# Products of pairs that read their base tile from SBUF, and a scaled stream with three PSUM banks

**Trace summary.** One profiled execution on the slowest core, in us unless ns is written; L12 is line 12 of the kernel. 1 busy time (PEld: TensorE's weight loads), 2 busy tenths in 40 slices (PEclk: granted clock), 3 DMA queues, 4 the chain that ended last, 5 costly groups with the idle time before them and its releaser, 6 DMA issues.

```text
span 1751.9 us, 32809 instructions
## 1 busy us (share of the span) xinstructions
PE 1655.1 (94%) x7080; PEld 1317.0 (75%) x7080; DVE 1528.0 (87%) x4742; ACT 1372.7 (78%) x4502; POOL 1332.9 (76%) x1036
## 2 busy tenths in 40 slices
PE   0299999999999999999999999999999999999999
PEld 0268788787887788878877888878888778888873
DVE  1249999999999999999989999999999999899884
ACT  1298888888888888888878888888888888888850
POOL 7678888888888888888878888878887876666530
PEclk9999999999999999999999999999999999999999
DMA  3567666666676677666756766766677666767430
GB/s 105 146 136 162 155 137 156 157 158 132 154 161 153 136 159 162 147 142 159 162 117 158 162 131 157 161 154 137 155 161 161 132 152 153 158 134 158 87 74 0
DMA packets 131702, 248.76 MB, mean 142 GB/s; under 512 B 24130, under 2 KB 53058, under 8 KB 131427
## 3 DMA queue, kind: packets, MB, share of 16 engines
q0 software_dynamic: 45056, 138.44, 43.2%
q1 hardware_dynamic: 86498, 109.02, 19.8%
HBM read 100.57 MB, written 12.59 MB: 65 GB/s over the span
## 4 chain that ended last, share of the span: by engine, by line
PE 85%; DVE 5%; issue 3%; ACT 2%; POOL 2%; DMA 1%; SPq 0%; DVEq 0%; ACTq 0%
PE bank L590 28%; PE bank L592 27%; PE bank L591 27%; DVE chain L482 4%; POOL rows L235 2%; ACT work L348 2%; PE bank L610 1%; PE bank L662 1%; DVE pair_z L432 1%; ACT pair_hi L327 0%; PE bank L654 0%; PE bank L652 0%; PE bank L653 0%; POOL pair_lo L247 0%; DMA base<-turned 0%
## 5 line engine op out<-in xcount | busy, mean ns | idle before, releaser
L348 ACT ACTIVATE work<-bank,x_rows 128x128 f32<-128x128 f32 x4096 | 1159.6, 385 | 245.3 <-PE bank L592 235.2
L482 DVE SCALAR_TENSOR_TENSOR chain<-bank,x_rows,chain 128x128 f32<-128x128 f32 x3072 | 848.3, 340 | 61.2 <-PE bank L592 56.7
L590 PE MATMUL bank<-w_h,cur_h 128*128 128x512 f32 x2048 | 811.9, 396 | 17.5 <-ACT work L348 15.4
L592 PE MATMUL bank<-w_l,cur_h 128*128 128x512 f32 x2048 | 798.0, 390 | 0.0
L591 PE MATMUL bank<-w_h,cur_l 128*128 128x512 f32 x2048 | 798.0, 390 | 0.0
L590 PEld LDWEIGHTS bank<-w_h,cur_h 128*128 128x128 f32 x2048 | 384.3, 188 | 139.0 <-ACT work L348 57.2
L592 PEld LDWEIGHTS bank<-w_l,cur_h 128*128 128x128 f32 x2048 | 384.4, 188 | 81.8
L591 PEld LDWEIGHTS bank<-w_h,cur_l 128*128 128x128 f32 x2048 | 384.7, 188 | 75.3
L261 POOL TENSOR_TENSOR scaled_sum<-work 128x512 f32<-128x512 f32 x256 | 341.8, 1335 | 81.4 <-ACT work L348 70.7
L247 POOL TENSOR_TENSOR pair_lo<-pair_z,pair_hi 128x1024 fp32r<-128x1024 f32 x128 | 330.4, 2582 | 66.5 <-ACT pair_hi L327 39.1
L482 DVE SCALAR_TENSOR_TENSOR chain<-bank,x_rows,scaled_sum 128x128 f32<-128x128 f32 x1024 | 285.4, 339 | 69.7 <-PE bank L592 66.1
(11 more groups left out here) (54 smaller groups left out, 580.7 us busy)
## 6 DMA issues: line engine op xcount, KB each, us to landing
work<-work POOLq DMA_DIRECT2D x256, 512.0 KB, 5.0
rot<-turned SPq DMA_DIRECT2D x256, 256.0 KB
base<-turned SPq DMA_DIRECT2D x64, 256.0 KB, 4.4
turned<-columns SPq DMA_DIRECT2D x256, 32.0 KB
last_hl<-turned SPq DMA_DIRECT2D x128, 64.0 KB, 4.2
rows<-tbl,ids_now POOLq DMA_INDIRECT x256, 4.1
turned<-columns SPq DMA_DIRECT2D x256, 16.0 KB
work<-w SPq DMA_DIRECT2D x1, 2048.0 KB, 10.1
```

Of the source, the lines that this page charges most:

```text
L348: mul = act.activation(scaled[:, d, g, N * j:N * j + N], bank[:, U_SCALED + g % 2, N * j:N * j + N], ACT.Copy, scale=x_rows[:, r % 8, f, d ...
L482: dve.scalar_tensor_tensor(chain[:, d, j, :], bank[:, U_CHAINED[g], N * j:N * j + N], x_rows[:, slot % 8, GROUP * (GROUPS + g) + j, d:d + ...
L590: pe.matmul(acc, wh, hi, start=start, stop=False)
L592: return pe.matmul(acc, wh, lo, start=False, stop=stop)
```

**Starting point.**

- time, median of 3: 1754.38 us (1754.09 to 1754.78)
- the profiled execution, its span: 1753.9 us, 1751.9 us
- granted TensorE clock, mean: 0.998
- busy PE, DVE, ACT, POOL: 1655.1, 1528.0, 1372.7, 1332.9 us
- products of pairs (L432): 256, 674 ns each
- copy of base into PSUM (L360): 64, 620 ns each (median)
- load of base, issue to landing: 4.4 us (median)
- sum of layer two (L516): 56, shortest 679 ns, median 1527 ns
- halving of chains (L494): 128, shortest 670, median 680, longest 1721 ns
- PE starts from 806.03 to 815.77 us, without a stall: 43 steps, 0.2265 us each

**Computes.**

```python
e = stack([tbl_f[ids[:, f]] for f in range(32)], axis=1)      # 1024 x 32 x 32
x0 = prev = e
for W in (filter_0, filter_1):                                 # 32*32 -> 128, 32*128 -> 128
    z = einsum('bhd,bmd->bhmd', x0, prev).reshape(b, h * m, d)
    cur = relu(einsum('bpd,pn->bnd', z, W[0]))
    prev = cur
    outs.append(cur)
z = sum(concatenate(outs, axis=1), axis=-1)                    # 1024 x 256
h = relu(concatenate([z, dense_ctx], axis=1) @ W_top1 + b_top1)
h = relu(h @ W_top2 + b_top2)
y = h @ W_top3
```

**Modification.** The product of pairs takes the base tile in SBUF instead of its copy in PSUM bank 5. The copy by ScalarE and its semaphore are gone; the load of the next base tile now waits for the four products of the block before. The scaled stream goes round three banks (0, 1, 5) over the 16 quarters of a block, the last quarter on bank 1, and TensorE's waits for ScalarE are set to the last user of each bank.

```diff
-ACT_AT = {"cur_1": 1, "cur_high_1": 2, "pair_high_2": (6, 9), "fifth_high_4": 7, "rows_4": 12, "base_3": 14}
+ACT_AT = {"cur_1": 1, "cur_high_1": 2, "pair_high_2": (6, 9), "fifth_high_4": 7, "rows_4": 12}
...
-        U_SCALED, ACC1, BASE = 0, 4, 5
+        ACC1, U_SCALED = 4, (0, 1, 5) * 5 + (1,)
...
-                wait_count(sp, base_ready, k)
+                wait_count(sp, paired, 4 * k)
                 sp.dma_start(base[:], rows_from(k % 4, 0, 0, 4, COLS)).then_inc(base_in, 16)
...
-                    mul = act.activation(scaled[:, d, g, N * j:N * j + N], bank[:, U_SCALED + g % 2, N * j:N * j + N],
+                    mul = act.activation(scaled[:, d, g, N * j:N * j + N], bank[:, U_SCALED[q], N * j:N * j + N],
...
-                    if q == ACT_AT["base_3"] and has(i, inner, 3):
-                        act.wait_ge(base_in, 16 * (i + 4))
-                        wait_count(act, paired, 4 * (i + 3))
-                        act.activation(bank[:, BASE, :], base[:], ACT.Copy).then_inc(base_ready, 1)
...
-                        dve.wait_ge(base_ready, i + ahead + 1)
+                        dve.wait_ge(base_in, 16 * (i + ahead + 1))
...
-                    dve.tensor_tensor(pair_z[:, a, :], rot[:, (r + ahead) % 2, a, :], bank[:, BASE, :], ALU.mult).then_inc(paired, 1)
+                    dve.tensor_tensor(pair_z[:, a, :], rot[:, (r + ahead) % 2, a, :], base[:], ALU.mult).then_inc(paired, 1)
...
-                    wait_count(pe, group_scaled, n - 1)
-                    group_products(bank[:, U_SCALED + g % 2, :], GROUP * g, d, slot % 4).then_inc(u_scaled_made, 1)
+                    place = GROUPS * d + g
+                    wait_count(pe, group_scaled, n - (3 if place in (0, 2) else 1 if place in (1, QUARTERS - 1) else 2))
+                    group_products(bank[:, U_SCALED[place], :], GROUP * g, d, slot % 4).then_inc(u_scaled_made, 1)
```

More of the change, by code:

```diff
@@ L137, in build_program @@
         columns_made, turned_out, x_rows_ready = sem("columns_made"), sem("turned_out"), sem("x_rows_ready")
-        base_in, rot_in, last_in, base_ready = sem("base_in"), [sem("rot_even_in"), sem("rot_odd_in")], [sem("last_even_in"), sem("last_odd_in")], sem("base_ready")
+        base_in, rot_in, last_in = sem("base_in"), [sem("rot_even_in"), sem("rot_odd_in")], [sem("last_even_in"), sem("last_odd_in")]
         paired = sem("paired")
```

**Estimate beforehand.** VectorE was to pace the kernel: 25.2 - 1.3 + 1.9 = 25.8 us per block, above TensorE's 24.7 and the present 25.2, so 64 x 0.6 = 38 us more. Forecast 1790 us, range 1735 to 1830.

**After the run.** Change in run time: +3.8%.

| | before | after |
|---|---|---|
| time, median of 4 | 1754.58 us | 1823.13 us |
| ratio | | 1.0385 (1.0373 to 1.0398) |
| profiled execution, span | 1751.9 us | 1820.1 us |
| granted clock, mean | 0.998 | 0.997 |

What follows compares the result with a forecast made beforehand.

Steps and rivals of the forecast that it cites:

- VectorE has 1.3 us idle in a block, TensorE's floor is 24.7 us: Mid-kernel, a block takes 25.2 us with VectorE idle for 1.3; its 109 matmuls alone, unstalled, would take 24.7 us.
- A product with two SBUF inputs waits for the GpSimd instruction in hand: Products of pairs: expected to wait until GpSimd is through, like layer two's sum, which took 1.71 us instead of 0.68.
- 1.9 us of waits in a block, from 1.4 us at the third product and 1.0 us at the fourth: Products in GpSimd's subtraction (1.4 us) and addition (1.0 us); first two meet little, shifts give some back: 1.9 us per block.
- Nothing else grows: VectorE's block: only the products' 1.9 us was added, 25.2 - 1.3 + 1.9 = 25.8 us; no other instruction was lengthened.
- The third bank is worth up to 32 us to TensorE, and nothing where VectorE paces: Scaled stream: third bank and 0.62 us less ScalarE work save TensorE 0.5 us per block, about 32 us, unless VectorE paces.
- The later load of base costs nothing: Load of the next base tile: issued a dozen quarters before use, lands in 4.4 us, so costs nothing.
- If the waits stay near 0.6 us in a block, 1728 us: Strongest opposite case: products settle in GpSimd's gaps, TensorE stays the pace, 1728 us; chance of faster 0.21.

**Why the prediction came out as it did.**

The main cause of the 68.5 us: VectorE's instructions wait for GpSimd, on an engine that had 1.35 us to spare in a block. With base in SBUF, the third product of pairs in each block waits until GpSimd's subtraction is through; that made VectorE's products 83.0 us longer, about as much as the 86.4 us of idle time that were used up. The sum of layer two, which nobody touched, came to wait for two GpSimd additions in place of one; that is another 87.4 us, and most of it came out at the end. In all, VectorE's busy time rose by 154.9 us.

Two runs show it. With the sum alone moved one quarter earlier, to where GpSimd adds nothing, the changed kernel took 1760.9 us instead of 1823.1, while the same move took only 7 us off the kernel before. So some 55 of the 68.5 us hang on the sum's wait, and the rest of the change costs some 13. And with GpSimd's subtraction cut to 8 of 512 columns, the same products took 759 ns instead of 998, the sum 701 instead of 2689 and the kernel 1726.7 us (timed once), while the same cut took only 10 us off the kernel before. So it isn't the two SBUF operands in themselves that cost, but what GpSimd does beside them.

The forecast was 1790 us, with a range of 1735 to 1830; measured were 1823. Step by step:

- *VectorE has 1.3 us idle in a block, TensorE's floor is 24.7 us.* Right. The slack that was eaten is 86.4 / 64 = 1.35 us. With the short subtraction the changed kernel made a block in 24.8 us.
- *A product with two SBUF inputs waits for the GpSimd instruction in hand.* Right in the changed kernel, and read from the sum in the trace of before: the wait of the sum and that of the third product end 0.55 us after GpSimd is through. It is not the whole rule: with two banks a third product waited for two GpSimd instructions (3.33 us).
- *1.9 us of waits in a block, from 1.4 us at the third product and 1.0 us at the fourth.* Too large: the products grew by 83.0 / 64 = 1.3 us. The third takes 1.87 us in the mean, so it waits 1.2. The fourth takes 0.72 us, as it comes just behind the third's wait, when the addition that it was to meet is nearly through. I laid two waits on the timeline of before and did not let the first move the second.
- *Nothing else grows.* This is the step that failed. The term for VectorE's other instructions that wait for GpSimd was missing: the sum of layer two grew by 87.4 / 64 = 1.4 us in a block. I had the sum's wait in hand as evidence and took it for a fixed cost. So the two rows grew by 2.7 us in a block where I had 1.9. VectorE's busy time, with all other rows and the overlaps in it, grew by 154.9 / 64 = 2.42 us; less the slack of 1.35 us that is 1.07 us on every block instead of 0.6. The forecast's side and its range owe something to luck: with the products' wait at its measured 1.3 us and the sum still left out, the same working gives 25.2 - 1.3 + 1.3 = 25.2 us for a block, which is no change at all. The wait that was put too high stood in for part of the one that was left out.
- *The third bank is worth up to 32 us to TensorE, and nothing where VectorE paces.* Half right. The second half is wrong: with the products in SBUF and only two banks the kernel took 1867.0 us. There ScalarE stands still up to 2.97 us for the late product, with the scaling that frees the banks behind it in its order, and TensorE's weight loads wait 122.1 us for it in the middle 1400 us, against 19.5 us with three banks. The bank bought 44 us, as a buffer against the very waits that the other part of the change made. The 32 us were never seen alone: borrowing a bank that is free for part of a block gave 1757.3 us, since a new wait took the place of part of the old. With the long subtraction away in both kernels the whole change gains some 18 us (the changed one timed once).
- *The later load of base costs nothing.* Right: no product waits for it between 200 and 1600 us of the changed kernel. It lands in 5.2 us instead of 4.4.
- *If the waits stay near 0.6 us in a block, 1728 us.* By the same figures TensorE would then pace at 24.7 us for a block, which gives 1722 us. It didn't come to that.

What stays open is how both parts of the change together bring two additions onto the sum. Neither part does it alone: with base in SBUF and two banks the sum took 1299 ns in the mean, and with three banks and the subtraction cut short 701. The traces show what differs. In the changed kernel GpSimd's second addition follows the first without a gap: additions of its kind, four in a block, wait for ScalarE only 8.0 us in the middle 1400 us. In the kernel before they wait 45.5 us, with two banks 39.9, and there is a gap in which the sum gets through. With the subtraction cut short the sum starts 1.9 us after the add does (median), when the add is over. So it seems to take both a ScalarE that has run ahead, as the third bank allows, and a GpSimd that is late. This is read from traces; no run tests it by itself.

**What to carry to other kernels.**

Before an operand of a VectorE instruction is moved from PSUM to SBUF, look at what GpSimd does at that moment, and at what set it off: an operation that GpSimd starts because of the first half of a batch can lie on the second half in every block, as it did here. When VectorE gets longer, price again every one of its instructions that was seen to wait for GpSimd or has two SBUF inputs, since each can slide onto GpSimd's work; here the one that nobody touched took as much more of VectorE's time as the four that were changed. An engine at 95% in the steady part has a small account: 1.35 us in a block here. And busy time is not the whole bill: with two banks VectorE had idle time left (378.01 us busy of 400) and the kernel took 1867.0 us, as the late product held up ScalarE and through it TensorE.

**What the runs showed of the hardware.**

- The one whose record starts first didn't always win. In the changed kernel the sum's record starts at 658.67 us, GpSimd's add at 659.03, and the add takes its usual 1.34 us while the sum waits for it and for the next one. The Trainium skill (SBUF — State Buffer, SBUF: two separate sides) says that whichever of the two starts first gets the shared ports for the whole instruction. The recorded starts don't bear that out here, though VectorE's starts overlap the instruction ahead by some 0.08 us and are no exact mark of when it reaches for the operands.
- A waiting VectorE instruction can be passed over once more: with base in SBUF and two banks, the third product at 1014.89 us let two GpSimd instructions through and took 3.33 us, while in the changed kernel, with three banks, the one at 807.81 us came in between two that were as close, and took 1.85 us. What decides it wasn't found.
- GpSimd pays as well: the addition that begins at 809.07 us in the changed kernel, while the third product is still being served, takes 1.72 us instead of 1.29.
- An instruction with a single SBUF input can wait too: the sum's form that opens a tile (it takes the maximum of `out` and 0) took 407 ns at its shortest, and 3.2 us behind two GpSimd additions.
- GpSimd's issue of a gather didn't hold a product back: in the changed kernel, the one that starts at 404.01 us, inside such an issue (403.67 to 404.74 us), takes 0.68 us.
